# Routed expert tiles: hidden rows transposed by transfers in SBUF, second product two tiles behind, weights loaded in pieces

**Profile.** The page is one execution under the profiler, slowest core; times in us unless marked ns, Lnnn a source line. Parts: engine busy times, 40 slices in busy tenths (PEclk is TensorE's granted clock), DMA queues, the critical chain, the costliest instruction groups (busy, mean ns, idle before and its releaser), DMA issues.

```text
span 1858.7 us, 25815 instructions
## 1 busy us (share of the span) xinstructions
PE 1817.3 (98%) x8763; PEld 1316.9 (71%) x8823; DVE 788.1 (42%) x1361; ACT 539.8 (29%) x742; POOL 198.1 (11%) x310
## 2 busy tenths in 40 slices
PE   8799999999999999999999999999999999899999
PEld 6588888888877778778778655555555555588887
DVE  5666566566633322223223123333222233356665
ACT  6544444444324323333232012211111122111110
POOL 1000110111101101111011000000000000222221
PEclk9899999999999999999999999999999999999999
DMA  6436555447635443243335896642666771567674
GB/s 240 172 124 206 174 163 167 146 158 224 211 118 163 142 138 110 102 147 123 104 130 176 172 252 132 136 98 69 141 140 143 166 165 45 207 231 261 254 256 147
DMA packets 198615, 299.83 MB, mean 161 GB/s; under 512 B 86112, under 2 KB 128224, under 8 KB 194528
## 3 DMA queue, kind: packets, MB, share of 16 engines
q1 hardware_dynamic: 173136, 205.10, 35.8%
q0 software_dynamic: 15136, 74.46, 15.1%
q10 hardware_dynamic: 10224, 18.62, 2.7%
HBM read 207.69 MB, written 107.48 MB: 170 GB/s over the span
## 4 chain that ended last, share of the span: by engine, by line
PE 93%; DVE 2%; DMA 2%; ACT 1%; issue 1%; POOL 0%; SPq 0%; ACTq 0%; DVEq 0%; POOLq 0%
PE ps_a L1489 14%; PE ps_c L1561 12%; PE ps_b L1489 12%; PE ps_b L1573 10%; PE ps_a L1427 9%; PE ps_b L1427 9%; PE ps_a L1561 6%; PE ps_a L1612 6%; PE ps_c L1612 6%; PE ps_d L1401 3%; PE ps_c L1395 2%; PE ps_d L1585 1%; DMA we<-in_w 1%; PE ps_c L1502 1%; PE ps_c L1503 1%
## 5 line engine op out<-in xcount | busy, mean ns | idle before, releaser
L1561 PE MATMUL ps_c<-we,rt_gt 128*128 x1123 | 306.3, 353 | 4.9 <-POOLq L670 2.1
L1489 PE MATMUL ps_a<-xt,wu 128*128 128x512 f32 x1152 | 266.1, 390 | 0.0
L1489 PEld LDWEIGHTS ps_a<-xt,wu 128*128 128x128 f32 x1152 | 215.6, 188 | 44.8
L1489 PE MATMUL ps_b<-xt,wu 128*128 128x512 f32 x960 | 224.1, 392 | 0.0
L1489 PEld LDWEIGHTS ps_b<-xt,wu 128*128 128x128 f32 x960 | 180.7, 189 | 38.2
L1561 PE MATMUL ps_a<-we,rt_gt 128*128 x545 | 207.3, 380 | 0.0
L1573 PE MATMUL ps_b<-we,rt_ht 128*128 x828 | 194.2, 379 | 2.7 <-DVE rt_ht L1286 1.1
L1561 PEld LDWEIGHTS ps_c<-we,rt_gt 128*128 128x128 bf16 x1136 | 111.1, 98 | 97.5 <-issue 5.5
L1573 PEld LDWEIGHTS ps_b<-we,rt_ht 128*128 128x128 bf16 x852 | 83.3, 98 | 98.3 <-issue 2.1
L890 ACT ACTIVATE rl_sil<-ps_c 128x192 f32<-128x192 f32 (+1 forms) x142 | 58.1, 461 | 312.1 <-PE ps_a L1561 312.1
L1295 DVE TENSOR_TENSOR rt_rh<-rl_sil,ps_c 128x192 bf16<-128x192 f32 x71 | 25.2, 354 | 283.5 <-ACT rl_sil L890 283.5
(11 more groups left out here) (213 smaller groups left out, 2433.0 us busy)
## 6 DMA issues: line engine op xcount, KB each, us to landing
we<-in_w POOLq DMA_DIRECT2D x16, 1408.0 KB, 15.5
y_d<-rl_y ACTq DMA_DIRECT2D x71, 256.0 KB, 2.8
rows_xraw<-in_xt SPq DMA_DIRECT2D x32, 512.0 KB, 4.6
rows_xr<-in_x SPq DMA_DIRECT2D x32, 512.0 KB, 3.5
x_d<-rows_xr SPq DMA_DIRECT2D x32, 512.0 KB, 3.5
xt_d<-rows_x2t SPq DMA_DIRECT2D x32, 512.0 KB, 3.6
hid_xo<-x_d SPq DMA_DIRECT2D x32, 512.0 KB, 4.9
late_xd<-x_d SPq DMA_DIRECT2D x32, 512.0 KB, 3.6
```

The costliest lines, as they stand in the source:

```text
L1489: ins = eng.matmul(bank[:, i], m.wu[k][:, hw, c, :], xb[:, hx, c, :], start=first and c == 0, stop=last and c == DC - 1)
L1561: ins = eng.matmul(to, m.gt[t % GR][:, c, :], m.we[:, bass.ds(place + (c * 2 * HID + first), cols)], start=c == 0, stop=c == DC - 1)
```

**Timings so far.**

| | before |
|---|---|
| median of 3 runs | 1859.1 us (1857.01 to 1859.62) |
| the profiled execution's own time | 1860.36 us |
| its span | 1858.7 us |
| mean granted TensorE clock | 0.993 |
| TensorE busy, whole span | 1817.3 us (98%) |
| TensorE busy, 1300 to 1400 us | 99.35 of 100 us |
| VectorE busy, 1300 to 1400 us | 28.57 of 100 us |
| DMA share, 1046 to 1120 us | 0.96 |
| DMA share, 1300 to 1400 us | 0.65 |

**Reference program.**

```python
BS, SLEN, DIM = (2, 1024, 1024)      # x is (4, 1024, 1024): 4096 tokens
HIDDEN = 704; E = 8; TOP_K = 2
def _grouped_swiglu(xr, w1, w2, w3, group_sizes):
    xb = xr.astype(jnp.bfloat16)
    ...
    h = jax.nn.silu(jax.lax.ragged_dot(xb, w1t, group_sizes))
    h = h * jax.lax.ragged_dot(xb, w3t, group_sizes)
    return jax.lax.ragged_dot(h, w2t, group_sizes).astype(xr.dtype)
...
scores = jax.nn.sigmoid((xt @ gate_w.T).astype(jnp.float32))
_, sel = jax.lax.top_k(scores + expert_bias[None, :], TOP_K)
...
routed_in = xt[tok_idx] * scores_sorted[:, None]
routed_out = _grouped_swiglu(routed_in, w1, w2, w3, num_tokens_per_expert)
shared = jax.nn.silu(xt @ sw1.T) * (xt @ sw3.T) @ sw2.T
out = shared.at[tok_idx].add(routed_out)
```

**Modification.** The hidden rows of a tile are transposed by a DMA from SBUF to SBUF, issued by SyncE after the gather of tile t+4; TensorE's transposes and VectorE's copy are gone. The second product of a tile comes after the first product of the tile two later. The rings of hidden rows have three buffers instead of two, that of gathered rows five instead of seven, with gathers four tiles ahead instead of six. The weights come in four pieces of 704 KB and three of 512 KB, and from the second expert on GpSimd waits for each piece before it issues the next.

```diff
-GR = 7
-GD = 6
+GR = 5
+GD = 4
+HR = 3
...
+            def turn_h(t):
+                if t == 0:
+                    eng.wait_ge(s.c_pad, HR)
+                eng.wait_ge(s.v_rh, 2 * (t + 1))
+                if t >= HR:
+                    eng.wait_ge(s.p_dn, t - HR + 1)
+                eng.dma_start(m.ht[t % HR][:], m.rh[t % HR][:], transpose=True).then_inc(s.d_ht[t % HR], 16)
+
             for t in range(ET):
                 if t + GD < ET:
                     load_g(t + GD)
+                turn_h(t)
                 if t == 3:
...
             def load_up(k, e):
                 buf = (k + 2) % EBUF
-                for cs in (slice(0, DC // 2), slice(DC // 2, DC)):
+                for n in range(DC // 2):
+                    cs = slice(2 * n, 2 * n + 2)
                     eng.dma_start(m.w_up[buf][:, cs, :],
                                   w13[bass.ds(e, 1)][:, :, cs, :].rearrange("o p c n -> p (o c) n")).then_inc(
                                       s.d_wup[buf], 16)
+                    if k >= 1:
+                        eng.wait_ge(s.d_wup[buf], 16 * (DC // 2 * (k // EBUF) + n + 1))
...
+                for n in range(HC // 2):
+                    cs = slice(2 * n, 2 * n + 2)
+                    eng.dma_start(m.w_down[buf][:, cs, :],
+                                  w2[bass.ds(e, 1)][:, :, cs, :].rearrange("o p c n -> p (o c) n")).then_inc(
+                                      s.d_wdn[buf], 16)
+                    if k >= 1:
+                        eng.wait_ge(s.d_wdn[buf], 16 * (HC // 2 * (k // EBUF) + n + 1))
...
             for t in range(ET):
                 routed_silu(t)
-                if t >= 1:
-                    y_left(t - 1)
-                    store_y(t - 1)
+                if t >= 2:
+                    y_left(t - 2)
+                    store_y(t - 2)
...
             def routed_product(t):
-                if t >= 2:
-                    eng.wait_ge(s.p_ht, t - 1)
+                if t >= HR:
+                    eng.wait_ge(s.d_ht[t % HR], nth(t - HR, HR))
...
             for t in range(ET):
                 place, up_loaded, down_loaded = plan_of(t)
                 routed_up(t, place, up_loaded)
-                if t >= 1:
-                    routed_down(t - 1, *before)
-                ht_turn(t)
-                before = place, down_loaded
-            routed_down(ET - 1, *before)
+                if t >= 2:
+                    routed_down(t - 2, *before[0])
+                before = (before + [(place, down_loaded)])[-2:]
+            routed_down(ET - 2, *before[0])
+            routed_down(ET - 1, *before[1])
```

More of the change, by code:

```diff
@@ L104, in __init__ @@
         self.p_ru, self.a_sil, self.v_rh = one("p_ru"), one("a_sil"), one("v_rh")
-        self.p_ht, self.v_ht, self.p_dn, self.a_y, self.v_y, self.d_y = (
-            one("p_ht"), one("v_ht"), one("p_dn"), one("a_y"), one("v_y"), ring("d_y", 2))
+        self.d_ht, self.p_dn, self.a_y, self.v_y, self.d_y = (
+            ring("d_ht", HR), one("p_dn"), one("a_y"), one("v_y"), ring("d_y", 2))
         self.c_pad, self.g_turn = one("c_pad"), one("g_turn")
@@ L252, in __init__ @@
         self.gt = [rt(f"gt{p}", [P, DC, P], BF16) for p in range(GR)]
-        self.rh = [rt(f"rh{p}", [P, HC * P], BF16) for p in (0, 1)]
-        self.ht = [rt(f"ht{p}", [P, HC, P], BF16) for p in (0, 1)]
+        self.rh = [rt(f"rh{p}", [P, HC * P], BF16) for p in range(HR)]
+        self.ht = [rt(f"ht{p}", [P, HC, P], BF16) for p in range(HR)]
         rl = region("rl", a1 + 57344, 7168)
@@ L642, in load_up @@
                                       s.d_wup[buf], 16)
+                    if k >= 1:
+                        eng.wait_ge(s.d_wup[buf], 16 * (DC // 2 * (k // EBUF) + n + 1))
             def load_down(k, e):
                 buf = (k + 2) % EBUF
-                eng.dma_start(m.w_down[buf], w2[bass.ds(e, 1)].rearrange("o p c n -> p (o c) n")).then_inc(
-                    s.d_wdn[buf], 16)
+                for n in range(HC // 2):
[5 more added lines that the diff above has]
+                        eng.wait_ge(s.d_wdn[buf], 16 * (HC // 2 * (k // EBUF) + n + 1))
             def expert_of(k):
@@ L665, in gpsimd_program @@
                         m.dsp[t % 2 * TOPK + k][:], None).then_inc(s.d_dsp[t % 2 * TOPK + k], 16)
[L668 to L674, removed]
+            for p in range(HR):
                 eng.memset(m.rh[p][:, HID:HC * P], 0.0).then_inc(s.c_pad, 1)
@@ L689, in gpsimd_program @@
                 load_up(k, e)
+                if k == 0:
+                    load_down(k, e)
+                    eng.wait_ge(s.d_wup[2], 16 * DC // 2)
+                    eng.sem_inc(s.g_w, 1)
+                    eng.wait_ge(s.d_wdn[2], 16 * HC // 2)
+                    eng.sem_inc(s.g_w, 1)
+                    continue
+                eng.sem_inc(s.g_w, 1)
                 if k >= EBUF:
@@ L693, in gpsimd_program @@
                 load_down(k, e)
-                loaded(k)
+                eng.sem_inc(s.g_w, 1)
             eng.wait_ge(s.d_y[0], nth(ET - 1, 2))
@@ L926, in scalar_program @@
                     hidden_high(t - 60)
-            y_left(ET - 1)
-            store_y(ET - 1)
+            for t in (ET - 2, ET - 1):
+                y_left(t)
+                store_y(t)
             for t in range(3, NT):
@@ L1279, in vector_program @@
                         plan()
-            def ht_out(t):
-                eng.wait_ge(s.p_ht, t + 1)
-                if t >= 2:
-                    eng.wait_ge(s.p_dn, t - 1)
-                eng.tensor_copy(m.ht[t % 2][:].rearrange("p c n -> p (c n)"),
-                                m.pd[:, 1].bitcast(BF16)[:, 0:HC * P]).then_inc(s.v_ht, 1)
             def routed_product(t):
-                if t >= 2:
-                    eng.wait_ge(s.p_ht, t - 1)
+                if t >= HR:
+                    eng.wait_ge(s.d_ht[t % HR], nth(t - HR, HR))
                 ups = (m.pc[:, 1, REST:2 * REST], m.pa[:, 0])
@@ L1294, in routed_product @@
                     eng.wait_ge(s.a_sil, 2 * t + i + 1)
-                    eng.tensor_tensor(m.rh[t % 2][:, cols], m.sil[:, cols], ups[i], ALU.mult).then_inc(s.v_rh, 1)
+                    eng.tensor_tensor(m.rh[t % HR][:, cols], m.sil[:, cols], ups[i], ALU.mult).then_inc(s.v_rh, 1)
             def y_right(t):
@@ L1322, in vector_program @@
             for t in range(ET):
-                if t >= 1:
-                    ht_out(t - 1)
                 routed_product(t)
-                if t >= 1:
-                    y_right(t - 1)
+                if t >= 2:
+                    y_right(t - 2)
                 if 10 <= t < 10 + HC:
@@ L1333, in vector_program @@
                     hidden_low(t - 60)
-            ht_out(ET - 1)
+            y_right(ET - 2)
             y_right(ET - 1)
@@ L1566, in routed_down @@
                 eng.wait_ge(s.g_w, down_loaded)
-                eng.wait_ge(s.v_ht, t + 1)
+                eng.wait_ge(s.d_ht[t % HR], nth(t, HR))
                 if t >= 1:
@@ L1572, in routed_down @@
                     for i in (0, 1):
-                        ins = eng.matmul(m.pb[:, i], m.ht[t % 2][:, c, :],
+                        ins = eng.matmul(m.pb[:, i], m.ht[t % HR][:, c, :],
                                          m.we[:, bass.ds(place + (DC * 2 * HID + c * D + i * 512), 512)], start=c == 0, stop=c == HC - 1)
                 ins.then_inc(s.p_dn, 1)
[L1577 to L1586, removed]
             eng.wait_ge(s.v_plan, PLAN)
@@ L1590, in tensor_program @@
             eng.wait_ge(s.a_x2t, NT)
+            before = []
             for t in range(ET):
```

**Effect.** New time over old: 0.993, so faster.

| | before | after |
|---|---|---|
| median | 1858.73 us (4 runs) | 1845.92 us (4 runs, 1843.46 to 1848.98) |
| ratio of after to before | | 0.993, 95% interval 0.9913 to 0.9948 |
| the profiled execution's own time | 1860.36 us | 1843.49 us |
| its span | 1858.7 us | 1841.9 us |
| mean granted TensorE clock | 0.993 | 0.992 |

The change is 12.8 us (0.7%) faster at the median; its profiled execution is one of the two shorter ones of four, 16.8 us shorter in its span than that of before.

The account below looks back on a forecast made before the run. TensorE was taken to bound the routed stage; 1859.1 - 23.4 (transposes) + 2 (start) + 2 (end) + 4 (stall at tile 4) + 1 (stray late transfers) = 1844.7, stated as 1844 us, range 1834 to 1858.

Parts of the forecast that it names:

- The transposes' time: Routed stage, TensorE: dropping six transposes of hidden rows per tile saves 0.33 us in each of seventy-one tiles, 23.4 us.
- That the transfers keep up: Transposing transfers in the routed stage: landing in 7 to 9 us behind a 704 KB piece, with some 12.5 us allowed.
- stray late transfers: Transposing transfers that land late here and there: some 1 us more in all.
- The way in which the forecast saw it ending slower: Transposes wait some 20 us behind weight pieces, 8 us too late in seven later experts: about 1901 us; slower, chance 0.12.
- The stall at tile 4: Late stage's raw weights hold the issuing queue ahead of tile 4's transposition: 4 us of stall.
- The start: Start of the routed stage: tile 1's first product can't hide behind a second product, about 2 us lost.
- The end: End of the routed stage: the last transfer is waited for some 2 us longer than the 1.06 us of before.

**Why the prediction was right in its time, and which steps missed.**

Forecast were 1844 us and a range of 1834 to 1858; measured, 1845.9 us. The main cause is that TensorE, which bounds the routed stage, no longer makes the six transposes of a tile: its period fell from 7.69 to 7.34 us, 24.9 us in 71 tiles. With only the transposes put back on TensorE, and the later second product and the weight pieces kept, the kernel took 1860.4 us, the time of before.

- **The transposes' time**, forecast as 0.33 us a tile or 23.4 us from one tile's rows: right, 0.35 us and 24.9 us over many tiles.
- **That the transfers keep up**, forecast from a landing in 7 to 9 us behind one piece against 12.5 us allowed: right in the outcome, with both figures rough. The forecast's own terms leave 13.2 us (two tiles of 7.34 us less 1.5 us), and the order left 12.9 us. A piece of 704 KB was put at 4 us and landed after 7.5 us at the median; the hidden rows landed after 4.7 us at the median with a piece in flight (3.9 us over all), but after 11.0 us at most, 1.9 us inside the limit. The 1 us set aside for stray late transfers was not needed: apart from tile 4 none was late. Both other parts of the change are needed for it: with the weights in whole transfers a block landed after 24.7 us and the kernel took 1904.7 us, and with the second product one tile behind it took 1879.6 us. The way in which the forecast saw it ending slower, at 1901 us with 8 us of waiting in each of seven experts, is what the whole transfers do, with waits of 5 to 12 us.
- **The stall at tile 4**, where six raw weight transfers stand ahead of the hidden rows in SyncE's queue, forecast at 4 us: the mechanism was right, the size was less than half of what came. It cost 8.7 us in the profiled execution, 6.91 us of waiting and 1.76 us more in the second product behind it, which ran at the lower clock. The forecast gave no working for its 4 us. The runs show it: the hidden rows were issued 10.7 us after they were written and took 9.1 us to land, against 12.9 us that the order leaves. With one of the six transfers issued per tile the stall was gone and the kernel took 1836.3 us, 9.6 us less. This is where most of what the gain lacks went.
- **The start**, forecast 2 us longer, since tile 1's first product has no second product beside it to hide the making of the hidden rows: the wait came, but the start as a whole got no longer. A second wait of 1.86 us is there, but before the change the first product behind a wait of 1.63 us ran at a mean clock of 0.79 and lost 1.7 us, which went away; the two even out. Not foreseen at all: four gathers ahead instead of six let GpSimd start the first weights 4.3 us sooner, and the stage no longer begins with a wait of 2.08 us for them.
- **The end**, forecast 2 us longer for the last transfer: missed in cause and size. The last two second products waited 0.97 and 0.98 us for the copy of the results out of PSUM, 0.9 us more than before in all, and not for the transfers of their hidden rows, which had landed 2.7 us after issue.

That the sum came within 2 us of the measured time is in part luck: the stall was put 4.7 us too low, while the start, the end and the stray transfers were put some 4 us too high in all, the transposes' time 1.5 us too low, and the earlier start of the stage was not in it.

The parts for the profiled executions: -24.9 for the transposes, +8.7 for the stall, -0.2 for the start, +0.9 for the end, -2.3 for the stage's earlier start, and +1.3 for the first wait on the gathers of results in the late stage (7.24 us instead of 5.91) make -16.5 us; the spans differ by 16.8 us. Of these the 2.3 us hold for this pair of executions only: the first matmul of the stage stood up to 2.8 us later in the profiles of other kernels with four gathers ahead. The median gained less, 12.8 us, since two of the four executions took about 5 us longer. No profile was taken of those, so what they lost is not shown; with the raw weights spread the four lay within 3 us, which fits a stall of varying length at tile 4 but does not prove it.

The Trainium skill, "VectorE: DVE Perf Modes", section "The three transpose paths", gives 390 ns for a 128x128 transpose on TensorE and 1309 ns by DMA, and its section "Rules for kernel authors" advises TensorE where a destination in PSUM will do. The trace agrees on the order (the row of six on TensorE took 0.50 us, far less than six times 390 ns, and one transfer of all six blocks at least 2.7 us), but here the slower path was the better one, as TensorE is the bound and the transfer's time is hidden.

**What to carry to other kernels.**

Work that the bounding engine does can move to a path with several times the latency if the order of the work leaves more room than that path's worst landing, and what else is in flight then has to be cut down to fit: the move, the distance and the small pieces only pay together. Look at the issuing queue too: anything large that is issued ahead of a transfer with a deadline delays it, and spreading it over the tiles cost nothing and gave back 9.6 us. A stall of TensorE can cost more than its length: after one of 6.91 us the twelve matmuls behind it took 1.76 us longer at a lower granted clock, while after waits of 0.97 and 1.86 us the matmuls ran at their usual pace.

**What the runs showed of the hardware.**

- A transposing transfer of 128x768 bf16 within SBUF landed after 2.7 us undisturbed, 4.7 us at the median and 11.0 us at most with a weight piece of 704 or 512 KB in flight, and 24.7 us where 4.35 MB of weights were issued within about a microsecond of it (it at 1058.36, they from 1057.40 to 1059.07 us); the last of those weights took 24.1 us. It was issued by SyncE and the weights by GpSimd; standing in another queue did not let it land before them. The Trainium skill, "DMA: Bandwidth & Descriptors", section "Issuing engines are not separate DMA queues", says that transfers of all issuing engines run on the same 16 DMA engines and interleave; the trace agrees on the sharing, and the 24.7 us show how little the interleaving helped a small transfer among large ones.
- Six transfers of 512 KB were issued within 4.57 us, but the transposing gather behind them took 11.34 us to be issued, against a median of 1.3 us. With 4.35 MB of weights just issued by GpSimd a gather took 19.04 us to be issued although SyncE had no large transfer ahead of it. What holds the issue up is not shown.
- After an idle time of 6.91 us twelve matmuls that need 2.59 us took 4.35 us, at a mean granted clock of 0.61 in the 5 us around them.
